# Mixing units, recurrence and both transformer blocks in one Block, with the decay summed per half of the sequence

## The diff under test

The second and third Block become one, so the barrier and the clearing of semaphores between them are gone. The functions of the layers are made once and used for both transformer blocks (`layers_on_...`), those of the units stand in `mixing_on_...`, and all of them stand in one list of orders per engine, with new numbers throughout. Where the barrier gave the order, stages wait on semaphores instead, and the recurrence's buffers are placed where they overlap only what is finished. The decay's stages are called once per half, and tiles 0 to 3 need only half 0. The clamp is folded into the subtraction: the logarithm is taken of (1 + x) times the root of e, so the constant -0.5 comes with it. Matmuls on the identity at the seam (4 and 7) are left out. Semaphores that one engine alone uses in sequence are joined into one.

```diff
-        s = Stream(0, 0, 0, [0] * 4)
-        with ExitStack() as phase:
-            f = FfnMemory(nc, phase, 0)
-            with semaphores(nc, B1_SEMS + ZEROED_SEMS) as sem_b:
-                zeroed = {late: sem_b[first] for late, first in zip(LATE_SEMS, ZEROED_SEMS)}
-                transformer_layers(nc, mem, f, {**sem, **sem_b, **zeroed}, s, True, b=a)
...
-        with semaphores(nc, B2_SEMS + B3_SEMS + LATE_SEMS) as sem_b:
-            merged = {**sem, **sem_b}
-            f = LateFfnMemory(nc, nc.sbuf_base, T - RESTART)
-            transformer_layers(nc, mem, f, merged, later, False, r=recurrence(nc, mem, a, merged), stored=stored, out=out)
+        later_mem = LateFfnMemory(nc, nc.sbuf_base, T - RESTART)
+        with ExitStack() as phase:
+            early_mem = FfnMemory(nc, phase, 0)
+            merged_blocks(nc, mem, early_mem, s, later_mem, later, a, sem, stored, out)
...
-            if b is not None:
-                for i in range(NG):
-                    dve_wait("b_abs", (i + 1) * UNITS // NG)
-                    nc.vector.tensor_scalar(b.w[:, half(i)], b.w[:, half(i)], 0.0, -0.5, ALU.min, ALU.add) \
-                        .then_inc(sem["b_min"], 1)
-                for i in range(NG):
-                    dve_wait("b_min", i + 1)
-                    dve_wait("b_log", i + 1)
-                    nc.vector.tensor_tensor(b.w[:, half(i)], b.w[:, half(i)], b.log[:, half(i)], ALU.subtract) \
-                        .then_inc(sem["b_w_ready"], 1)
-                for i in range(NG):
-                    dve_wait("b_w_ready", i + 1)
-                    nc.vector.tensor_tensor_scan(b.cum[:, half(i)], b.resets[:, :], b.w[:, half(i)], 0.0, ALU.mult, ALU.add)
-                for i in range(NG):
-                    dve_wait("b_half", i + 1)
-                    nc.vector.tensor_tensor(b.kb[:, 0, half(i)], b.ar[:, 0, half(i)], b.half[:, half(i)], ALU.mult)
...
+    def log_decay(i):
+        dve_wait("b_log", 3 * (i + 1))
+        nc.vector.scalar_tensor_tensor(out=b.w[:, m.half(i)], in0=b.w[:, m.half(i)], scalar=0.0, in1=b.log[:, m.half(i)],
+                                       op0=ALU.min, op1=ALU.subtract).then_inc(sem["b_w_ready"], 1)
+
+    def summed_decay(i):
+        dve_wait("b_w_ready", i + 1)
...
+        nc.vector.tensor_tensor_scan(b.cum[:, m.half(i)], b.resets[:, :], b.w[:, m.half(i)], 0.0, ALU.mult, ALU.add) \
+            .then_inc(sem["b_cum"], 1)
...
+    def softplus_decay(i):
+        mem.tables(EXP_LN)
+        act_wait("b_z_ready", UNITS // NG * (i + 1))
+        nc.scalar.activation(b.log[:, m.half(i)], b.w[:, m.half(i)], ACT.Abs).then_inc(sem["b_log"], 1)
...
+        nc.scalar.activation(b.log[:, m.half(i)], b.log[:, m.half(i)], ACT.Ln, bias=mem.root_e,
+                             scale=ROOT_E).then_inc(sem["b_log"], 1)
```

Of VectorE's one list, the part at the seam (units, halves, and the first stages of the recurrence; the numbers are the places in the order):

```diff
+                (units, (191, 197, 203, 212), mixing["mixed_0"]),
+                (units, (193, 198, 206, 215), mixing["mixed_1"]),
+                (units, (194, 200, 208, 218), mixing["mixed_2"]),
+                (units, (201, 205, 214, 229), mixing["decay_input"]),
+                (units, (204, 209, 224, 238), mixing["key_norms"]),
+                (units, (207, 217, 242, 256), mixing["keys_normalised"]),
+                (halves, (210, 241), mixing["log_decay"]),
+                (halves, (211, 250), mixing["summed_decay"]),
+                (halves, (219, 284), mixing["decayed_keys"])] + r.vector(dve, dve_wait))
...
+            (range(1), (213,), first_exponents),
+            (R_TILES, (228, 246, 267, 289, 311, 334, 367, 384), accumulate(0)),
+            (R_TILES, (223, 232, 244, 275, 288, 309, 350, 365), level_keys(0, 1)),
+            (R_TILES, (216, 234, 262, 277, 295, 320, 349, 375), level_queries(0, 2, 3, 4)),
```

More of the change, by code:

```diff
@@ L33 @@
 LN_EPS = 1e-5
+ROOT_E = math.exp(0.5)
 MASKED = -1e25
@@ L239, in group_with, with run @@
         return next(q for q in range(len(self.groups)) if self.last_item(q) >= g)
[L241 to L248, removed]
+def run(stages, issued=None):
+    order = sorted((at, n, i) for n, (of, places, _) in enumerate(stages) for at, i in zip(places, of))
+    for _, n, i in order:
+        stage = stages[n][2]
+        stage(i)
+        if issued is not None:
+            issued[stage.__name__] = issued.get(stage.__name__, 0) + 1
 class Waits:
@@ new lines, with __init__, has_output, made @@
+class Mixing:
+    def __init__(self, mem):
+        self.mem = mem
+    def has_output(self, u):
+        return (u + 1) * TILES > RESTART
+    def made(self, kind, u):
+        return u if kind in ("r", "low_g", "g", R, G) else u + 1
+    def kinds_of(self, pair, u):
+        return [g for g in PAIRS[pair] if self.has_output(u) or g not in (R, G)]
+    def xd_before(self, pair, u):
+        return sum(len(self.kinds_of(pair, n)) + (PAIRS[pair][0] in self.kinds_of(pair, n)) for n in range(u))
+    def xd_parts(self, pair, u):
+        return self.xd_before(pair, u) + len(self.kinds_of(pair, u))
+    def cols(self, u):
+        return slice(u * COLS, (u + 1) * COLS)
+    def half(self, i):
+        return slice(i * HALF, (i + 1) * HALF)
+    def tiles(self, u):
+        return slice(u * TILES, (u + 1) * TILES)
+    def bank(self, g):
+        return self.mem.bank45[:, 0:COLS] if g % 2 else self.mem.bank3[:, 0:COLS]
+    def projected(self, kind):
+        return self.mem.bank45[:, 512:512 + COLS] if kind in ("r", "low_a", "v", "gate") else self.mem.bank67[:, 0:COLS]
+    def late_bank(self):
+        return self.mem.bank67[:, 512:512 + COLS]
@@ new lines, in src, with dst, __init__, after @@
+def src(mem, layer):
+    return mem.ub if layer % 2 else mem.ua
+def dst(mem, layer):
+    return mem.ua if layer % 2 else mem.ub
+class Banks:
+    def __init__(self, wait, issued, m):
+        self.wait, self.issued, self.m = wait, issued, m
+    def after(self, name, count, *stages):
+        before = sum(self.issued.get(stage, 0) for stage in stages)
+        if before:
+            self.wait(name, count(before))
+    def paired(self, first, second):
+        assert self.issued.get(first, 0) == self.issued.get(second, 0)
+    def within(self, first, second):
+        assert self.issued.get(first, 0) == self.issued.get(second, 0) + 1
+    def layers_0(self):
+        self.after("hT_ready", itself, "transpose_u")
+        self.after("u_updated", itself, "out_proj")
+        self.after("f_moments", lambda n: 4 * n - 3, "shift_rows")
+        self.after("f_hnT_ready", itself, "transpose_hn")
+        self.after("b_xT_ready", itself, "turn_x")
+    def bank0(self):
+        self.paired("turn", "chunk_values")
+        self.layers_0()
+        self.after("c_hat", lambda n: 2 * n, "turn")
+        self.after("c_z0", itself, "turn")
+    def layers_12(self):
+        self.after("squares_ready", itself, "queries_keys")
+        self.after("rotated", itself, "queries_keys")
+        self.after("f_hidden_ready", itself, "up_value")
+        self.after("b_mix_ready", itself, "mix")
+    def bank12(self):
+        self.paired("low_levels", "high_level")
+        self.layers_12()
+        self.after("c_acc", itself, "low_levels")
+    def mixed(self):
+        for pair in range(3):
+            self.after(f"b_xd_{pair}", partial(mixed_parts, self.m, pair), f"miu_{pair}")
+    def projected(self, *kinds):
+        for kind in kinds:
+            self.after(f"b_read_{kind}", partial(projected_kind, self.m, kind), f"project_{kind}")
+    def layers_3(self):
+        self.after("v_ready", itself, "values")
+        self.after("oT_ready", itself, "values_by_probs")
+        self.after("f_out_ready", itself, "down")
+        self.mixed()
+    def outputs_3(self):
+        self.after("c_y_ready", from_restart, "state_outputs_1")
+        self.after("d_coef_ready", lambda n: 1, "coef")
+        self.after("d_yT_ready", itself, "turn_y")
+        self.after("d_added", lambda n: 3 * n - 2, "project_o")
+    def bank3(self):
+        self.paired("own_outputs", "state_outputs_1")
+        self.layers_3()
+        self.outputs_3()
+    def layers_4(self):
+        self.after("qT_ready", itself, "transpose_q")
+        self.after("pT_ready_0", itself, "transpose_probs_0")
+        self.mixed()
+    def bank4(self):
+        self.layers_4()
+        self.after("c_own_ready", itself, "own")
+        self.after("c_s_ready", states_made, "state_0", "state_1", "state_2", "state_3")
+    def layers_5(self):
+        self.after("kT_ready", itself, "transpose_k")
+        self.after("pT_ready_1", itself, "transpose_probs_1")
+    def powers(self, parity):
+        made = sum((self.issued.get(f"square_{n}", 0) + 1 - parity) // 2 for n in range(LEVELS))
+        tiles, squares = divmod(made, LEVELS)
+        if made:
+            self.wait(f"c_p_ready_{parity}", (LEVELS - 1) * tiles + min(squares, LEVELS - 1))
+            self.wait(f"c_u_ready_{parity}", LEVELS * tiles + (squares if squares > 1 else 0))
+    def bank5(self):
+        self.layers_5()
```

(222 more changed lines are left out.)

2232 lines of the change are left out of this document (1007 added, 1225 removed).

## The program it belongs to

```python
x = x + _L0_attn_a_ref(_layernorm(x), ...)
x = x + _L0_ffn_ref(_layernorm(x), ...)
x = x + _L0_attn_b_ref(_layernorm(x), ...)
x = x + _L0_ffn_ref(_layernorm(x), ...)

def timemix(x, ...):                 # _L0_attn_b_ref
    xm = x + dx * x_miu
    mix = jnp.tanh(xm @ x_A).reshape(Bn, Tn, 6, 32)
    miu = lambdas + jnp.einsum('btgk,gkc->gbtc', mix, x_B)
    r_in, w_in, k_in, v_in, a_in, g_in = x[None] + dx[None] * miu
    ...
    w = -jax.nn.softplus(-(w_miu + jnp.tanh(w_in @ w_A) @ w_B)) - 0.5
    k = k / jnp.maximum(jnp.linalg.norm(k, axis=-1, keepdims=True), 1e-12)
    a_gate = jax.nn.sigmoid(a_time + a_in @ a_A @ a_B) * 2.0
    kk = k * jnp.exp(jnp.minimum(w * 0.5, 0.0))
    y = wkv7(r, w, kk, v, -k, k * a_gate)
    ...
def step(S, inp):                    # of wkv7, over the tokens
    sa = jnp.einsum('bhij,bhj->bhi', S, at)
    S = S * dt[:, :, None, :] + sa[..., None] * bt[:, :, None, :] + vt[..., None] * kt[:, :, None, :]
    y = jnp.einsum('bhij,bhj->bhi', S, rt)
```

## Where the time went without the edit

| | before |
|---|---|
| time, median of 3 runs | 563.42 us (562.97 to 565.24) |
| span of the profiled execution, slowest core | 563.4 us |
| TensorE busy | 455.1 us, 81% |
| VectorE busy | 406.6 us, 72% |
| ScalarE busy | 301.1 us, 53% |
| GpSimd busy | 301.3 us, 53% |

### Its profile

The page is one execution under the profiler, slowest core; times in us unless marked ns, Lnnn a source line. Parts: engine busy times, 40 slices in busy tenths (PEclk is TensorE's granted clock), DMA queues, the critical chain, the costliest instruction groups (busy, mean ns, idle before and its releaser), DMA issues. The chain is left out here.

```text
span 563.4 us, 14558 instructions; the slowest of 8 cores (557.7 to 563.4 us)
## 1 busy us (share of the span) xinstructions
PE 455.1 (81%) x5648; PEld 327.3 (58%) x5648; DVE 406.6 (72%) x1091; ACT 301.1 (53%) x913; POOL 301.3 (53%) x414
## 2 busy tenths in 40 slices
PE   1854667999988999898995767889897789867985
PEld 0644235777755768785653355667554477544774
DVE  3344489987889988678647898876748975679754
ACT  0420137986937898722344345634412887167861
POOL 2522567867465777422433979353345584158730
PEclk9967689999999999999999759787959999998999
DMA  8930001100000201000000000000000200010000
GB/s 225 274 111 1 0 20 39 39 22 20 10 11 9 58 21 38 12 1 1 0 2 1 2 4 4 2 4 4 3 2 1 56 22 10 20 37 2 21 10 23
DMA packets 11124, 16.12 MB, mean 29 GB/s; under 512 B 2352, under 2 KB 6320, under 8 KB 10928
## 3 DMA queue, kind: packets, MB, share of 16 engines
q1 hardware_dynamic: 11056, 15.20, 10.3%
HBM read 8.57 MB, written 0.33 MB: 16 GB/s over the span
## 5 line engine op out<-in xcount | busy, mean ns | idle before, releaser
L888 ACT ACTIVATE probs<-logits,neg_max 128x128 f32<-128x128 f32 x208 | 80.9, 393 | 2.2 <-DVE neg_max L509 1.9
L318 POOL TENSOR_TENSOR probs<-probs,sums 128x512 f32<-128x512 f32 x52 | 53.9, 1041 | 39.5 <-DVE sums L521 39.4
L335 POOL TENSOR_TENSOR rot_c<-rot_c,rot_s 128x1024 f32<-128x1024 f32 x26 | 61.4, 2361 | 22.6 <-DVE rot_s L554 22.6
L1191 PE MATMUL bank<-wqkv,hT 128*128 128x512 f32 x104 | 58.3, 689 | 13.0 <-DVE rot_s L554 10.8
L341 POOL TENSOR_TENSOR rot_c<-rot_c,rnorm 128x1024 f32<-128x1024 f32 x26 | 49.5, 1904 | 17.0 <-ACT rnorm L867 16.3
L841 ACT ACTIVATE sq<-bank 128x1024 f32<-128x1024 f32 x26 | 26.6, 1021 | 56.7 <-PE bank L1191 56.7
L1301 PE MATMUL bank<-hnT,w 128*128 128x256 f32 (+1 forms) x168 | 38.6, 370 | 4.6 <-DVE rot_s L554 2.5
L504 DVE TENSOR_TENSOR logits<-bank,mask 128x512 f32<-128x512 f32 x52 | 35.3, 679 | 8.1 <-PE bank L1283 7.9
L1191 PEld LDWEIGHTS bank<-wqkv,hT 128*128 128x128 f32 x104 | 20.3, 216 | 33.6 <-issue 29.4
L888 ACT ACTIVATION_READ_ACCUMULATOR probs<-logits,neg_max 128x1 f32 x208 | 39.7, 191 | 0.0
L509 DVE TENSOR_REDUCE neg_max<-logits 128x4 f32<-128x512 f32 x52 | 35.7, 686 | 1.8
(11 more groups left out here) (300 smaller groups left out, 1166.5 us busy)
## 6 DMA issues: line engine op xcount, KB each, us to landing
v<-v SPq DMA_DIRECT2D x48, 128.0 KB, 2.3
wqkv<-in_wqkv_dram SPq DMA_DIRECT2D x1, 1536.0 KB, 14.3
rope_raw<-in_rope_dram SPq DMA_DIRECT2D x1, 1024.0 KB, 8.6
w<-in_w_dram SPq DMA_DIRECT2D x1, 682.0 KB, 13.1
a_x<-in_x_own_dram SPq DMA_DIRECT2D x2, 256.0 KB, 4.5
x_res<-in_x_ring_dram SPq DMA_DIRECT2D x1, 512.0 KB, 10.4
wo<-in_wo_dram SPq DMA_DIRECT2D x1, 512.0 KB, 15.3
a_weights<-in_a_w_dram SPq DMA_DIRECT2D x1, 448.0 KB, 4.3
```

Of the source, the lines that this page charges most:

```text
L318: nc.gpsimd.tensor_tensor(f.probs[:, g % 4, heads], f.probs[:, g % 4, heads], f.sums[:, g % 4, 1, heads].unsqueeze(2).to_broadcast([P, H / ...
L335: nc.gpsimd.tensor_tensor(f.rot_c[:, g % 2], f.rot_c[:, g % 2], f.rot_s[:, g % 2], ALU.add).then_inc(sem["rot_summed"], 1)
L888: last = nc.scalar.activation(f.probs[:, g % 4, h, :], f.logits[:, g % 2, h, :], ACT.Exp, bias=f.neg_max[:, g % 4, h:h + 1], accum_out=f.s ...
L1191: last = nc.tensor.matmul(mem.bank12[:, a * 512:(a + 1) * 512], f.hT[:, c0:c0 + P], mem.wqkv[:, s.layer(g), a * 512:(a + 1) * 512], start= ...
```

## Forecast, written ahead of the run

Bound at the seam by a serial chain and the VectorE order behind it, not TensorE. Filling 7 and 3 us of VectorE idle time plus 1.6 us for the clamp gives about 11.5 us: 552 us, range 543 to 562.

## On the chip

The kernel now needs 4.6% less time.

The changed kernel takes 538.69 us (median of 4 runs, 537.87 to 539.08) against 564.33 us for the kernel before in the same job: ratio 0.954, 95% interval 0.951 to 0.957, so 25.6 us faster. The forecast was 552 us, with 543 to 562 as the range. The direction was right, and the gain that was forecast, 11.5 us, was less than half of what came.

The account below looks back on a forecast made before the run.

Parts of the forecast that it names:

- The later layers' new orders: Layers behind the seam: they keep their dependences, so their new orders were given nothing, 0 us.
- filling 10 us of VectorE's idle time: At the seam: 7 of 11.25 us VectorE idle from 290 to 330 us filled, plus 3 of 7.90 us ahead.
- folding the clamp: At the seam: the decay's clamp (1.62 us) goes into the subtraction, put at 1.6 us gained.
- Table loads on ScalarE and memsets on GpSimd: With the change: the memsets and a few more table loads were said to lie off the path.
- The way to the other side: Units 2 and 3: lower clock and waits stretch 14.22 us of TensorE work by half, about 570 us; slower: chance 0.07.
- VectorE sets the pace behind the seam: From 310 to 330 us: VectorE, busy 16.88 of 20 us, was said to set the pace.

## Looking back

### Why the prediction missed the size

The forecast was 552 us, 543 to 562: 11.5 us less by what happens at the seam, the place where the first block and the mixing units end and the recurrence begins, and nothing by the new orders behind it.

**The main cause of the 25.6 us is the new order of the stages of the recurrence and of the last transformer block, behind the seam.** With the overlap taken out and the first block and the units put back into their old order, the kernel took 562.1 us with the old order of what follows and 543.25 us with the new one: 18.9 us, by the order of the same stages alone. With the first block and the units in their new order the same exchange gave 19.0 us (569.93 against 550.95 us). Runs in which the last block stands wholly behind the recurrence split the 18.9 us: 4.8 us from the last block's own order, 7.9 us from the recurrence's, 6.2 us from how the two are interleaved. By the ratios to the kernel before, the whole is 0.7% for what is left of the change without new orders and overlap, 3.4% for these orders and 0.5% for the overlap.

- *The later layers' new orders were given nothing.* This is the step that failed: the term was put at 0, and together with the recurrence's order, which had no term, it measured 18.9 us. The reason given was that the later layers keep their dependences. They do, but in a kernel with fixed orders per engine an engine also waits behind a stage that isn't ready yet. In the last block's first layer VectorE idled 23.7 us of 82 with the old order and 14.0 of 70 with the new one. The idle time was there to read in the kernel before: 23.1 of the 81 us from 402 to 483 us.
- *The seam was priced at 11.5 us, by filling 10 us of VectorE's idle time and folding the clamp.* The direction is right: the first matmul of the recurrence came at 302.04 us instead of 317.50, while the last unit's keys came only at 318.75 us. But from 270 to 330 us only about 4.5 us of idle time were filled. Dropping the barrier, the clamp and the identity matmuls, with joined semaphores, was worth 3.4 us (0.7% under the kernel before, all orders old and no overlap). The overlap on top, with the order of the first block and the units that was made for it, against the best kernel measured without it (543.25 us), is worth 4.6 us, or 3.0 us by the ratios of the two jobs, whose intervals touch (0.951 to 0.957, and 0.956 to 0.963). That makes 6 to 8 us in all for a term put at 11.5. This error went the other way than the first one, so part of the closeness of 552 us to the measured 538.69 is luck.
- *Why 15 us of head start shrink so.* The units were stretched to let the recurrence in: their last keys came 18.6 us later than before (318.75 against 300.13 us), and the tail of the units then shares VectorE and ScalarE with the recurrence. Taking the overlap out under the new units' order cost 12.3 us (550.95 us), which alone would have overstated it, since that order leaves gaps: the last keys came at 312.38 us with nothing in them.
- *Table loads on ScalarE and memsets on GpSimd, taken to lie off the path.* For the loads this step missed too. Functions that need different tables now take turns while units and recurrence run together: 26 loads instead of 17, at 1.28 us each, and ScalarE is busy 17.71 of the 20 us from 290 to 310 us where it was busy 9.25. One of VectorE's two longest waits at the seam, 2 us, is for exponents that ScalarE made behind such a load:

```profile
300.62 1.28 ACT L90 ACT_TABLE_LOAD   x1
303.46 0.49 DVE L2175 TENSOR_TENSOR b_q_lev<-b_ar,b_e_out 64x64 f32<-64x64 f32 x2 [1.99 <-ACT b_e_out L2028]
```

In the chain of work that ended last, these loads make 17.1% of the stretch from 275 to 325 us of the changed kernel, 8.5 us. With old units, new orders behind them and no overlap, one load stands in that chain between 258 and 325 us. What the loads cost the overlap is not shown, as no run took them out. Of the memsets on GpSimd nothing shows (busy 302.1 us against 301.3).
- *The way to the other side, units slowed by a lower clock and by waits behind recurrence work.* The waits came: the last keys were 18.6 us later. The clock did fall while units and recurrence ran together, to 0.50 from 308 to 312 us, after TensorE had been busy 2.16 of 4 us. But it stood at 0.50 in the same four microseconds of the kernel before, behind 4.76 us in which TensorE idled and before any matmul of the recurrence, so the recurrence's small matmuls are not what lowered it there. First the kernel before, then the changed one:

```profile
304.00:308.00 4.00, 0.00 (x0) 0.00 (x0) 3.18 (x4) 0.41 (x1) 0.00 (x0) 0.95 0.00 0
308.00:312.00 4.00, 3.72 (x5) 1.69 (x6) 2.41 (x17) 1.41 (x3) 2.81 (x9) 0.50 0.00 0
```

```profile
304.00:308.00 4.00, 2.16 (x22) 1.00 (x22) 3.94 (x17) 3.91 (x5) 3.84 (x12) 0.96 0.00 0
308.00:312.00 4.00, 2.32 (x20) 1.62 (x23) 1.83 (x10) 2.92 (x7) 1.46 (x2) 0.50 0.00 0
```

TensorE's work from 290 to 310 us did not stretch by half (14.39 us against 14.22), and the time fell.
- *VectorE sets the pace behind the seam.* It was busy 16.88 of the 20 us from 310 to 330 us, but GpSimd was busy 19.20 of them in the same row. That VectorE alone sets the pace there is not shown.

### What to carry to other kernels

When a change gives every engine a new order, price the orders: read how long the pacing engine idles in each stage behind the place of the change, and treat that idle time as what a better order can win, in the stages that the diff leaves alone in arithmetic too. Read the size of an overlap against the best kernel without it; an order that is made for the overlap looks bad alone, and undoing only the overlap counts that into its worth. Before an overlap is priced by one engine's idle time, look at what it does to the others: here a head start of 15 us gave back 3 to 5 us, while the table loads of ScalarE went from 17 to 26.

### What the runs showed of the hardware

The order also changed how long the same instructions take. These are VectorE's rows, by line, for the kernel before, `hn` and `b_q_lev` (count, then busy us and mean ns):

```profile
L600 DVE TENSOR_SCALAR hn<-h,h_moments,h_rstd 128x128 f32<-128x128 f32 x26 | 13.5, 559 | 1.2 <-POOL h_rstd L359 1.2
L2285 DVE TENSOR_TENSOR b_q_lev<-b_ar,b_e_out 64x128 f32<-64x128 f32 (+1 forms) x80 | 25.4, 368 | 0.7 <-ACT b_e_out L2150 0.2
```

and for the changed kernel:

```profile
L635 DVE TENSOR_SCALAR hn<-h,h_moments,h_rstd 128x128 f32<-128x128 f32 x26 | 9.4, 399 | 3.3 <-POOL h_rstd L494 3.3
L2175 DVE TENSOR_TENSOR b_q_lev<-b_ar,b_e_out 64x128 f32<-64x128 f32 (+1 forms) x80 | 20.7, 305 | 2.9 <-ACT b_e_out L2028 2.4
```

The same 106 instructions take 8.8 us less, out of 12.8 us that VectorE's busy time fell by. In the kernel before, a pair of `hn` takes 0.59 us where GpSimd is idle, and 2.62 us where it ends with a GpSimd addition:

```profile
116.61 0.59 DVE L600 TENSOR_SCALAR hn<-h,h_moments,h_rstd 128x128 f32<-128x128 f32 x2
168.28 2.62 DVE L600 TENSOR_SCALAR hn<-h,h_moments,h_rstd 128x128 f32<-128x128 f32 x2
168.44 2.38 POOL L335 TENSOR_TENSOR rot_c<-rot_c,rot_s 128x1024 f32<-128x1024 f32 x1 [0.52 <-DVE rot_s L554]
```

The Trainium skill, page "SBUF — State Buffer", section "Who interferes with whom", says that a tensor_scalar of VectorE can take the port pair that it shares with GpSimd, and that whoever comes first holds it for the whole instruction. By that rule the second `hn` waits until the addition ends at 170.82 us, and the trace agrees: the pair ends at 170.90 us. Between the two kernels that give the 18.9 us the same instructions go from 38.9 to 34.4 us, so VectorE is busy 4.5 us less by them; what that gives of the 18.9 us was not isolated. For `hn` it is little: most of what it saves goes with the new order of the first block (9.3 us where that order is in, without overlap, and 12.7 where it isn't).

The second thing that moved with the order is the granted clock. With all orders old and no overlap, TensorE did nothing from 300 to 315 us, and the rows show 0.52 there and 0.54 from 315 to 340 us, about the lower level (1.2 of 2.4 GHz). The new order behind the seam has 0.54 and 0.57 in these two stretches, so the two don't differ there. They differ from 400 to 430 us, with 0.77 in the old order:

```profile
300.00:315.00 15.00, 0.00 (x0) 0.00 (x0) 11.38 (x38) 5.96 (x11) 8.12 (x28) 0.52 0.00 1
315.00:340.00 25.00, 14.87 (x494) 11.86 (x494) 20.68 (x88) 10.98 (x33) 21.65 (x73) 0.54 0.01 4
...
400.00:430.00 30.00, 24.45 (x341) 15.05 (x343) 20.26 (x64) 8.93 (x23) 12.49 (x18) 0.77 0.01 2
```

and 1.00 in the new one:

```profile
400.00:430.00 30.00, 25.32 (x273) 14.48 (x270) 27.66 (x71) 15.51 (x53) 23.57 (x29) 1.00 0.12 28
```

The Trainium skill, page "TensorE: Matmul & The Clock Gate", section "Part 1: The HAM clock gate (the "warmup" mystery)", says that the throttled state is the default and that activity releases it, and the rows at the seam agree. No run held the clock fixed, but the cores of one kernel differ in it. Cores with a mean clock of 0.93 to 0.94 took 550.9 us with all orders old (12 cores) and 538.3 us with the new order behind the seam (19 cores); over all cores it is 556.2 and 539.3 us. So 12.6 of 16.9 us stand at an equal mean clock, and about 4 us go along with the better clock, as its cause or its consequence.
